# Five pre-fetched x tiles per group instead of four, a shallower ring, and one shared PSUM bank in an edge layer

### What does this kernel compute?

```python
h = jnp.maximum(_layernorm(x, axis=-1), 0.0)
# layer 0: gather h[dst], weigh, sum by src
w = deg_inv_sqrt[row] * edge_attr * deg_inv_sqrt[col]     # row = src, col = dst, 0 where row == col
agg = jax.ops.segment_sum(w[:, None] * h[col], row, num_segments=num_nodes)
x = x + agg + (deg_inv_sqrt * deg_inv_sqrt)[:, None] * h
h = jnp.maximum(_layernorm(x, axis=-1), 0.0)
# layer 1: gather h[src], times an edge filter, sum by dst, node MLP
edge_weights = jax.nn.silu(edge_attr_50 @ We1 + be1) @ We2 + be2
agg = jax.ops.segment_sum(h[src] * edge_weights, dst, num_segments=x.shape[0])
x = x + h + jax.nn.silu(agg @ Wn1 + bn1) @ Wn2 + bn2
```

### Which lines change?

X_AT gets tile 7, so five tiles of each of groups 1 to 38 are raw x rows: 190 in place of 152, with 38 fewer gathers from g_table. They are fetched 69 in the degree stage as before, ten in place of seven behind each of nine batches of coefficients, the last 27 in place of 12 behind the last coefficients, and four in place of eight in the edge stage. To make room, RING falls from 12 to 8 groups and AHEAD from 7 to 6; the fifth look-up takes a PSUM bank of its own, and the two halves of a group share one bank for their fifth tile, so that TensorE waits there until ScalarE has emptied it. ScalarE normalises group 2's raw rows behind group 1's sums.

```diff
--- before.py
+++ after.py
@@ -31,7 +31,7 @@
 K = 10
 NG = T // K
 PAIRS = K // 2
-RING = 12
+RING = 8
 OUT_RING = 4
 SUMS_RING = 8
 BATCH = 4
@@ -39,13 +39,13 @@
 PACE = 1
 UNIT = 5
 UNITS = K // UNIT
-AHEAD = 7
-X_AT = (3, 4, 8, 9)
-X_RUNS = ((3, 0, 2), (8, 2, 2))
+AHEAD = 6
+X_AT = (3, 4, 7, 8, 9)
+X_RUNS = ((3, 0, 2), (7, 2, 3))
 XT = len(X_AT)
 X_TILES = (NG - 1) * XT
-X_EARLY, X_LATE, X_BATCH = 67, 2, 7
-X_MORE = (4, 4)
+X_EARLY, X_LATE, X_BATCH = 67, 2, 10
+X_MORE = (4, 0)
 X_NODES = X_TILES - sum(X_MORE)
 KEPT, REFILLED = 16, 8
 DEEP = KEPT + REFILLED
@@ -586,7 +586,7 @@
                 key, weight = buf("key", [P, 2, K]), buf("weight", [P, 2, K])
                 dup, detour = buf("dup", [P, K]), buf("detour", [P, K])
                 head_p = [bank(f"head_p{k}", FIRST) for k in range(UNITS)]
-                rest_p = [bank(f"rest_p{k}", D) for k in range(UNITS)]
+                rest_p = bank("rest_p", D)
                 rest, term = (ph.enter_context(nc.sbuf_tensor(f"{n}_1", [3 * Q, D], F32)) for n in ("rest", "term"))
                 x_spread = buf("x_spread", [P, 2, XT * P], I32)
                 x_hot, x_main = buf("x_hot", [P, XT * P]), buf("x_main", [P, XT * P])
@@ -871,10 +871,12 @@
                                 sums[0:n, b, j:j + head, 0:D],
                                 head_p[k][0:n, 0:head * D].rearrange("p (j d) -> p j d", d=D), ACT.Copy)
                             if len(unit) > head:
-                                last = nc.scalar.activation(sums[0:n, b, j + head, 0:D], rest_p[k][0:n, :], ACT.Copy)
+                                last = nc.scalar.activation(sums[0:n, b, j + head, 0:D], rest_p[0:n, :], ACT.Copy)
                             last.then_inc(sums_ready, 1)
+                        if isinstance(g, int) and g < 2:
+                            x_norm(g + 1, 1 - b)
                         if isinstance(g, int) and g == 0:
-                            x_norm(1, 1)
+                            return
                         if with_x(g + 2):
                             x_norm(g + 2, b)
 
@@ -901,7 +903,9 @@
                             pe.wait_ge(compared, g * UNITS + (k + 2 * UNITS + 1))
                             pe.wait_ge(sums_ready, g * UNITS + (k + 1))
                             for m in range(len(unit)):
-                                to = rest_p[k][0:n, :] if m * D == FIRST else head_p[k][0:n, m * D:(m + 1) * D]
+                                if m * D == FIRST:
+                                    pe.wait_ge(sums_ready, g * UNITS + (k + UNITS))
+                                to = rest_p[0:n, :] if m * D == FIRST else head_p[k][0:n, m * D:(m + 1) * D]
                                 for later in range(m, len(unit)):
                                     at = block_at(later) + m * P
                                     last = nc.tensor.matmul(to, same[0:n, b, k, at:at + n], got[0:n, b, unit[later], :],
```

### What did one profiled run look like?

How to read it: one execution, slowest core, us unless ns; L and a number is a source line. 1 busy time by engine, 2 the same in 40 slices (tenths; PEclk the granted TensorE clock), 3 DMA queues, 4 the chain that set the end, 5 groups by cost and what they waited for, 6 DMA issues and landing times. The chain is left out here.

```text
span 2886.5 us, 35365 instructions
## 1 busy us (share of the span) xinstructions
PE 1381.7 (48%) x6912; PEld 1072.9 (37%) x6912; DVE 1769.2 (61%) x7260; ACT 959.3 (33%) x2284; POOL 2290.0 (79%) x2035
## 2 busy tenths in 40 slices
PE   6400134455544555555345544554455445544298
PEld 4300133344433444444333333333333333323298
DVE  8899757667667676676365545554555455545165
ACT  7687501111110111111034433443343334333165
POOL 8677678888888888888768888888888888887597
PEclk9855567766777776667667777777777777777699
DMA  4199745555555555555455555555555555555599
GB/s 159 47 406 414 246 78 99 91 102 99 87 102 99 90 99 89 103 99 87 69 122 121 114 107 104 126 110 106 105 127 108 106 104 127 108 106 107 143 414 394
DMA packets 251632, 398.77 MB, mean 138 GB/s; under 512 B 39004, under 2 KB 174106, under 8 KB 251576
## 3 DMA queue, kind: packets, MB, share of 16 engines
q1 hardware_dynamic: 113976, 294.00, 28.8%
q0 software_dynamic: 137600, 104.17, 28.5%
HBM read 216.81 MB, written 170.72 MB: 134 GB/s over the span
## 5 line engine op out<-in xcount | busy, mean ns | idle before, releaser
L1102 POOL DMA_INDIRECT m_table<-sums,sums_at x391 | 626.3, 1602 | 145.0 <-issue 116.2
L713 POOL DMA_INDIRECT z_table<-sums,sums_at x391 | 633.1, 1619 | 134.0 <-issue 128.3
L907 PE MATMUL head_p<-got,same 128*128 128x128 f32 x2186 | 351.5, 335 | 453.6 <-DMA got<-g_table,gather_at 453.6
L1325 PE MATMUL part_sums<-u_room,message 128*128 128x128 f32 (+4 forms) x782 | 269.9, 495 | 568.8 <-DVE message L1188 568.7
L907 PEld LDWEIGHTS head_p<-got,same 128*128 128x128 f32 x2186 | 345.3, 250 | 478.3 <-DMA got<-g_table,gather_at 285.0
L1081 POOL DMA_INDIRECT u_room<-z_table,gather_at x391 | 386.5, 988 | 120.6 <-issue 115.3
L1325 PEld LDWEIGHTS part_sums<-u_room,message 128*128 128x128 f32 (+1 forms) x782 | 170.1, 231 | 717.2 <-issue 639.9
L921 PE MATMUL dis_p<-dis_all,x_hot 128*128 128x391 f32 x304 | 191.6, 805 | 305.8 <-DVE x_hot L805 305.8
L1236 ACT ACTIVATE u_room<-u_room,coef 128x128 f32<-128x128 f32 x391 | 154.7, 480 | 541.1 <-DVE coef L165 541.1
L690 POOL DMA_INDIRECT got<-g_table,gather_at x239 | 253.9, 1062 | 72.9 <-issue 69.2
L752 DVE SCALAR_TENSOR_TENSOR junk<-spread,key,before 128x128 bf16<-128x128 int32 (+4 forms) x391 | 237.1, 606 | 0.1
(11 more groups left out here) (173 smaller groups left out, 3153.2 us busy)
## 6 DMA issues: line engine op xcount, KB each, us to landing
z_table<-zt SPq DMA_DIRECT2D x39, 660.0 KB, 9.9
zr<-z_table SPq DMA_DIRECT2D x39, 660.0 KB, 7.5
rows_n<-in_x SPq DMA_DIRECT2D x39, 640.0 KB, 11.4
g_table<-gt SPq DMA_DIRECT2D x39, 640.0 KB, 9.9
spread<-in_src_by_tile SPq DMA_DIRECT2D x78, 320.0 KB, 3.8
m_table<-zeros SPq DMA_DIRECT2D x78, 320.0 KB, 4.3
mn<-m_table SPq DMA_DIRECT2D x39, 640.0 KB, 12.0
out<-u_room SPq DMA_DIRECT2D x39, 640.0 KB, 13.2
```

The source lines that it names most:

```text
L713: pool.indirect_dma_start(z_table[:, :], bass.IndirectOffsetOnAxis(sums_at[0:n, b, j:j + 1], axis=0), sums[0:n, b, j, :], None, compute_op ...
L907: last = nc.tensor.matmul(to, same[0:n, b, k, at:at + n], got[0:n, b, unit[later], :], start=(later == m), stop=(later == len(unit) - 1))
L1102: pool.indirect_dma_start(m_table[:, :], bass.IndirectOffsetOnAxis(sums_at[0:n, b, j:j + 1], axis=0), sums[0:n, b, j, :], None, compute_op ...
L1325: last = nc.tensor.matmul(part_sums[:, 0:cols], message[0:n, (b + k) % 2, later, :], same[0:n, b, at:at + cols], start=(later == len(part) ...
```

### How fast was the old version?

| what | us |
|---|---|
| time, median of 3 runs (lowest, highest) | 2885.13 (2880.61, 2886.77) |
| profiled execution: its time, its span | 2888.19, 2886.5 |
| GpSimd busy, whole span | 2290.0 (79%) |
| VectorE, TensorE, ScalarE busy, whole span | 1769.2, 1381.7, 959.3 |
| node stage, 150 to 335 us: GpSimd waiting for statistics | 4.2 in 2 waits |
| 216 to 288 us: share of DMA, bytes moved | 1.02, 413 GB/s |
| 720 to 936 us: GpSimd, VectorE, TensorE busy of 216 | 177.58, 145.46, 107.65 |
| 720 to 936 us: share of DMA | 0.53 |

### What was expected?

GpSimd was taken to bound the edge stage and end the node stage. Node stage 43 us later, edge stage 57 saved, 25 lost to the longer chain: 43 - 57 + 25 = +11 us, 2896 us, between 2873 and 2915.

### Did it help?

The edit cost 1.6% of the run time.

The changed kernel takes 2931.49 us (median of 5 runs, 2923.41 to 2932.94) against 2884.63 us before on the same chip: ratio 1.016, 95% interval 1.0149 to 1.0171, 46.9 us slower. The profiled execution has a span of 2929.8 us.

A forecast was written before the change was run, and what follows sets the result against it.

The forecast's parts named there:

- GpSimd as the bound of the edge stage: Edge stage: GpSimd almost never idle, so a group of ten scatter-adds and six gathers costs 27.4 us.
- a longer chain that eats the saved gather: Edge stage, one-hot matrix to scatter: GpSimd comes about 1.7 us too early, 0.7 us lost per group, 25 us in all.
- the ring of row buffers: Row loads: the shallower ring may add a few microseconds where DMA is saturated.
- 42 more fetches by GpSimd: Node stage: 42 added fetches at 1.27 to 1.37 us, some 54 us; the stage ends some 43 us later.
- the gain of the edge stage: Edge stage: 57 us saved on GpSimd less 25 us lost to the longer chain; 32 us forecast.
- Taking the gathers away: Edge stage: one gather less per group saves 52 us over 38 groups, four raw rows not fetched 5 more; 57 us.
- the forecast's stall of 1.7 us: Edge stage: GpSimd reaches the scatter about 1.7 us before the eviction lets it start.
- a stall in one group is made up in the next: Edge stage: the chain starts at a gather issued ahead of the stalled scatter, so half of a stall is recovered.
- the comparisons: Edge stage chain: wider comparisons for the fifth tile add about 0.4 us by estimate.
- the look-ups: Edge stage chain: two more look-up matmuls add 1.4 us, from 5.58 us for eight.
- the slack of 1.4 us: Edge stage: last eviction ends at 1029.6 and the scatter starts at 1031.0, so the chain has 1.4 us to spare.
- The strongest counter-case: Edge stage: the chain has more slack than shown, no scatter waits, 14 us are gained: 2871 us; faster had chance 0.25.

### Why the forecast went the right way and was too small

The forecast was slower by 11 us (2896, range 2873 to 2915); measured were 46.9 us more than before. GpSimd as the bound of the edge stage, and a longer chain that eats the saved gather, were right as mechanisms. The failed step is the ring of row buffers, cut from 12 groups to 8: it was put at a few microseconds and cost 34 to 38. Two other terms were mis-sized, and their errors cancel.

**The main cause: the node stage ended 57.6 us later, and most of that is the ring.** The prediction gave 43 us, all of them for 42 more fetches by GpSimd, and a few microseconds for the ring. With only RING and AHEAD changed, from 12 and 7 to 8 and 6, the kernel before became 37.6 us slower and its node stage ended 34.0 us later. The added fetches and the rest of the change made the other 23.6 us. The ring was taken lightly because the forecast took the stage's GpSimd work as its length: only 7 us passed between GpSimd's last fetch and the next stage. That is true of the deep ring; with the shallow one GpSimd waited 27 us for statistics, and the added fetches then filled such waits: with the whole change but without its 38 added fetches the node stage ended 21.3 us earlier than with them, though they are 56 us of GpSimd's time. What they would cost with the deep ring was not run.

**That the rest came out near the forecast is luck.** Beside the ring's 34.0 us, the changes of stages sum to 23.6 - 12.1 - 2.2 = 9.3 us, near the 11 forecast. But the fetches were put at 43 us where 23.6 were left, and the gain of the edge stage at 32 us where it was 12.1: two errors of 20 us with opposite signs.

How the ring does it: rows for group g + 8 are asked for only when group g is done, and their statistics are made at the head of group g + 2, so that one group lies between instead of four. Before, the median landing of 640 KB of rows was 11.4 us and a group took about 5.0 us (24 groups of stores in 120 us), so four groups, 20 us, hid it. In the changed kernel the landing took 7.0 us, and one group (5.7 us with the ring alone cut, 21 groups in 120 us) does not hide even that; with two groups between, no wait for rows was left. With the ring of 12 but statistics ten groups ahead, so that again one group lies between, VectorE waited 29.4 us for rows, as long as with the ring of 8 (28.8), and DMA fell from 413 to 359 GB/s; the stage was then 13.8 us longer, and the kernel 19.0 us slower. The ring of 8 adds another 18.8 us. There GpSimd waited 27.2 us for statistics and ScalarE 23.1 us for coefficients, against 1.6 and 1.6 us with 12 groups and statistics ten ahead, and four groups of rows fewer were on hand at the start (2.6 MB; by estimate 6 us at the 413 GB/s shown). With 8 groups and statistics five ahead in place of six the waits for rows vanished and those for coefficients rose to 40.7 us, and the stage was still 23 us too long. How the 18.8 us divide between the coefficients' way and the rows on hand was not isolated.

**The edge stage gained 12.1 us where 32 were forecast.** The edge stage (1103.1 us before) was to be shorter by one gather per group, less what a longer chain of look-ups, sums and eviction loses by holding back a scatter-add. Taking the gathers away was priced well: with the degree factors of only two of five tiles looked up, so that scatter-adds waited 2.8 us in all, the stage was 51.1 us shorter than before (57 forecast). The loss to the longer chain was 39.0 us, forecast 25. A part of that is arithmetic: half of the forecast's stall of 1.7 us is 0.85 us per group, 32 us over 38 groups, not 0.7 and 25. Measured, GpSimd waited 2.7 us in every second group, 0.3 of them issue, so 1.2 us per group; beside the kernel with two look-ups, a group lasted 1.0 us longer (27.3 and 26.3 us), which is the 39.0 us. That a stall in one group is made up in the next was right: groups lasted 26.2 and 28.5 us in turn. The chain was mis-sized. In the kernel before, GpSimd's last gather of a group and the start of VectorE behind it:

```profile
1002.36 0.95 POOL L690 DMA_INDIRECT got<-g_table,gather_at  x1 [0.30 <-ACT sums L874]
...
1005.63 0.17 DVE L727 COPY gather_at<-dst_i 128x10 int32 x1 [5.54 <-DMA got<-g_table,gather_at]
```

The same chain in the changed kernel, on to the scatter-add that it holds back:

```profile
1049.39 1.02 POOL L690 DMA_INDIRECT got<-g_table,gather_at  x1 [0.30 <-issue]
...
1050.72 0.98 POOL L690 DMA_INDIRECT got<-g_table,gather_at  x1 [0.30 <-issue]
...
1055.09 0.17 DVE L727 COPY gather_at<-dst_i 128x10 int32 x1 [5.99 <-DMA got<-g_table,gather_at]
...
1068.33 0.89 DVE L805 SCALAR_TENSOR_TENSOR x_hot<-x_spread,tail_node,x_main 128x640 f32<-128x640 int32 x1
1069.27 6.28 PE L925 MATMUL dis_p<-dis_all,x_hot 128*128 128x391 f32 x10 [7.69 <-DVE x_hot L805]
...
1079.51 0.27 ACT L874 ACTIVATE sums<-rest_p 128x128 f32<-128x128 f32 x1
1080.63 1.62 POOL L713 DMA_INDIRECT z_table<-sums,sums_at  x1 [2.71 <-ACT sums L874]
```

Read from the last gather's end, the steps are:

| step | before, us | after, us |
|---|---|---|
| last gather issued to VectorE's start | 2.3 | 3.4 |
| VectorE, to the one-hot matrix | 13.8 | 14.1 |
| look-ups (8, then 10 matmuls) | 5.6 | 6.3 |
| sums | 3.7 | 3.4 |
| eviction | 0.9 | 0.9 |
| eviction to a scatter-add that waits for it | - | 0.9 |

The forecast had the comparisons (0.3 us; 0.4 forecast) and the look-ups (0.7; 1.4 forecast). The look-ups do not have one length. In all 15 groups of 540 to 1360 us that ended in a wait, the ten took 6.1 to 6.3 us from their start to that of the sums, at a granted clock of 0.53 to 0.55 of full speed, near TensorE's lower level; in the 15 other groups they took 4.8 to 5.2 us at 0.64 to 0.70. The eight before took 4.5 to 5.4 us, and the group shown, at 0.50, is among the slow ones. So every wait went with look-ups at the lower clock, some 1.3 us longer than the others; whether the clock brings the wait about, or the wait the clock, was not tried.

The forecast missed two terms. The rows came no earlier although GpSimd was ready earlier: counted from the first gather behind the scatter-adds, VectorE started after 5.7 us with two gathers and after 5.9 us with three (999.75 to 1005.63; the medians of some 30 groups are 5.7 and 5.95). So the 1.37 us saved on GpSimd were not saved on this chain. And a scatter-add that waits starts 0.85 us after the eviction's end, in all 15 waits; so of the slack of 1.4 us that the forecast read only 0.55 could be used. That the two remaining gathers' transfers stand behind those of the scatter-adds would explain the first; it was not tried. The Trainium skill, Perfetto Trace Analysis, section "DMA Instruction — SWDGE (GPSIMD)", says that the profiler ends such an instruction when the last descriptor is generated, not when the data has moved; the 3.4 us between the gather's end and VectorE's start agree.

The bank that the two halves share, on the other hand, cost nothing visible: TensorE shows no wait for ScalarE in the edge stage, and with two look-ups but the shared bank kept the stage gained 51.1 us.

**The strongest counter-case** of the forecast, 2871 us if no scatter-add waits, needed a node stage only 43 us longer. With next to no such waits (two look-ups) the kernel took 2889.2 us: even then the node stage, 55.2 us late, consumes all of the 51 us.

### What carries over to other kernels?

Before a ring of buffers is made shallower to pay for something else, count in groups both ways that it has to cover, from asking for the data to their first use (only whole groups that lie between count) and from there to their release, batches included, and compare them with the landing times and the length of a group. Here 12 groups with statistics seven ahead covered both, and 8 groups did not, whether statistics were six or five ahead: 33 and 23 us in a stage of 201. When an engine is relieved of work, look for the data dependence that starts at its last remaining instruction: if the data do not come earlier, the saving is worth only the slack that was there.

### What did the runs show of the hardware?

A DMA share near 1 did not mean full speed: in every kernel that asked for rows two groups ahead a share of 0.98 to 1.01 went with 357 to 378 GB/s (160 to 320 us), in place of 413 at 1.02 before (200 to 280 us), and at three groups a share of 0.99 to 1.01 with 379 to 384 GB/s. The median landing of the row loads was then shorter, 7.0 us in the changed kernel in place of 11.4, so fewer bytes were in flight, by estimate from rate and landing. Why the share stays near 1 in that state is open.

Gathers behind five scatter-adds were not there earlier when fewer were issued: 5.7 and 5.95 us (medians) from the first gather to VectorE's start with two and with three. That the transfers of the scatter-adds ahead set this time is not shown.

An indirect DMA on GpSimd that waited for ScalarE started 0.85 us after the end of what it waited for, in all 15 waits of the changed kernel from 540 to 1360 us; without a wait, 0.3 us pass between two of them.

The same ten look-up matmuls took 6.28 us in one group and 5.01 us in another (1069.27 and 1041.12 us), at a granted clock of 0.56 and 0.70.
